# Counting edges on GpSimd, contiguous one-hots for broad windows and narrower adjacency sections in a four-layer graph network

### What does this kernel compute?

```python
h = jnp.maximum(_layernorm(x, axis=-1), 0.0)
x = x + _L0_gnn_ref(h, ...)     # two SAGE convolutions with a batchnorm between
h = jnp.maximum(_layernorm(x, axis=-1), 0.0)
x = x + _L1_gnn_ref(h, ...)     # SchNet filters: msg = xp[src] * W(edge_attr, edge_weight)
h = jnp.maximum(_layernorm(x, axis=-1), 0.0)
x = x + _L2_gnn_ref(h, ...)     # two relational layers: xt = einsum('nd,rde->rne'), msg = xt[rel, src]
h = jnp.maximum(_layernorm(x, axis=-1), 0.0)
x = x + _L3_gnn_ref(h, ...)     # msg = (h @ kernel)[src] * edge_weight, selu

# in every layer:          agg = segment_sum(msg, dst)
# in a SAGE convolution:   agg = segment_sum(x[src], dst)
#                          cnt = segment_sum(ones, dst)
#                          mean = agg / maximum(cnt, 1)
```

### Which lines change?

- The destination one-hots, the count matmuls and the 26th plane leave the build. GpSimd makes the counts: for each group four `tensor_scalar` one-hots of fp32, one add of the two chunks of each unit, and two adds into the count half of `agg` at a column from a register, each behind a wait for the one before. They stay counts per partition; `sage_hidden` sums them over partitions by a matmul with ones, and takes the reciprocal of that. The gather turn's counts are made with the identity in place of ones, to the same end.
- The inverse counts per node (`inv_count`), made in `sage_hidden` before, are made at the head of the second SAGE round.
- For windows of 12 columns and more (96 of the 192 groups) the pair one-hots are written by four `tensor_scalar` with the four chunks apart, each contiguous, in place of one `tensor_tensor` with the chunks interleaved; TensorE reads them contiguously.
- The 13 sections get widths of their own, 204 to 270 columns (3193 in sum), in place of 272 (3536 in sum); products, stores, loads and clears follow.
- The gather turn of round 1 is done behind section 0, not behind the build; GpSimd's counts begin behind it.

```diff
-SEC_COLS = 272
+SEC_COLS = (268, 252, 270, 247, 238, 267, 240, 261, 221, 230, 243, 252, 204)
+MOST_COLS = max(SEC_COLS)
...
+TALL_WIN = 12
+FIRST_BUILT = 1
...
-        ones_b = sb("ones_b", [P, P], bf16)
-        dst_hot = sb("dst_hot", [P, 2, A_WIN, GROUP], bf16)
+        ident_b = sb("ident_b", [P, P], bf16)
+        dst_hot = sb("dst_hot", [P, UNITS, UNIT_CHUNKS, A_WIN])
+        dst_sum = sb("dst_sum", [P, UNITS, A_WIN])
...
-                    def inverses(q):
+                    def totals(q):
                         t, n = QUADS[q]
-                        pe.wait_ge(capped_z.sem, capped_z.at(q + 1))
                         if q >= 2:
-                            pe.wait_ge(m_ready.sem, m_ready.at(q - 1))
-                        nc.tensor.matmul(ps[6 + q % 2][:, 0:n * P], ones[:, :], h_cols[:, 1, t * P:(t + n) * P], start=True, stop=True
+                            pe.wait_ge(capped_z.sem, capped_z.at(q - 1))
+                        nc.tensor.matmul(ps[6 + q % 2][:, 0:n * P], ones[:, :], agg[:, 1, t * P:(t + n) * P], start=True, stop=True
...
-                    def means(q):
-                        t, n = QUADS[q]
-                        cols = slice(t * P, (t + n) * P)
-                        dve.wait_ge(z_made.sem, z_made.at(q + 1))
-                        nc.vector.tensor_tensor(m_cols[:, cols], agg[:, 0, cols], ps[6 + q % 2][:, 0:n * P], ALU.mult
-                                                ).then_inc(m_ready.sem, 1)
...
-                        own = m_cols[:, t * P:(t + n) * P].rearrange("p (t c) -> p t c", c=P)
-                        link(nc.vector.tensor_tensor(own, agg[:, 1, t * P:(t + n) * P].rearrange("p (t c) -> p t c", c=P), eye, ALU.mult),
-                             chain_v, dve)
-                        link(nc.vector.tensor_reduce(inv_count[:, t:t + n], own, AX.X, ALU.add), chain_v, dve)
-                        link(nc.vector.tensor_scalar(inv_count[:, t:t + n], inv_count[:, t:t + n], 1.0, None, ALU.max), chain_v, dve)
-                        link(nc.vector.reciprocal(inv_count[:, t:t + n], inv_count[:, t:t + n]), chain_v, dve)
-                        inv = inv_count[:, t:t + n].rearrange("p (t o) -> p t o", o=1).broadcast_to([P, n, P])
-                        nc.vector.tensor_tensor(h_cols[:, 1, t * P:(t + n) * P].rearrange("p (t c) -> p t c", c=P), eye, inv, ALU.mult
-                                                ).then_inc(capped_z.sem, 1)
-                        if q >= 1:
-                            means(q - 1)
+                        cols = slice(t * P, (t + n) * P)
+                        dve.wait_ge(z_made.sem, z_made.at(q + 1))
+                        nc.vector.tensor_scalar(agg[:, 1, cols], ps[6 + q % 2][:, 0:n * P], 1.0, None, ALU.max).then_inc(capped_z.sem, 1)
+                        dve.wait_ge(capped_z.sem, capped_z.at(q + 1))
+                        link(nc.vector.reciprocal(agg[:, 1, cols], agg[:, 1, cols]), chain_v, dve)
+                        nc.vector.tensor_tensor(m_cols[:, cols], agg[:, 0, cols], agg[:, 1, cols], ALU.mult).then_inc(m_ready.sem, 1)
...
+        def own_inverses(dve):
+            for q, (t, n) in enumerate(QUADS):
+                eye = ident[:, :].rearrange("p (o c) -> p o c", o=1).broadcast_to([P, n, P])
+                own = h_cols[:, 1, 0:n * P].rearrange("p (t c) -> p t c", c=P)
+                link(nc.vector.tensor_tensor(own, agg[:, 1, t * P:(t + n) * P].rearrange("p (t c) -> p t c", c=P), eye, ALU.mult), chain_v, dve)
+                link(nc.vector.tensor_reduce(inv_count[:, t:t + n], own, AX.X, ALU.add), chain_v, dve)
...
+        def load_pieces(pos):
+            at = SPLIT * SEC_COLS[ORDER[pos - 2]] // SEC_COLS[ORDER[pos]]
+            return (0, at), (at, N_TILES)
...
-        def product_tiles(pe, r, pos, buffer, first, end):
+        def product_tiles(pe, pos, k, first, end):
             for t in range(first, end):
-                last = nc.tensor.matmul(PRODUCT[pos % 2][:, 0:SEC_COLS], h_rows[:, t, :], adj[buffer][:, t, :],
+                last = nc.tensor.matmul(PRODUCT[pos % 2][:, 0:SEC_COLS[k]], h_rows[:, t, :], adj[k][:, t, :],
                                         start=(t == 0), stop=(t == N_TILES - 1))
                 if t + 1 in (SPLIT, N_TILES):
                     last.then_inc(product_made.sem, 1)
...
+        def build_tensor(pe, sections):
+            for k in sections:
+                g0, n = SEC_GROUPS[k]
                 done = 0
                 for i in range(n):
                     g, w = g0 + i, window_of(g0 + i)
                     pe.wait_ge(pairs_ready.sem, g + 1)
                     for u in range(UNITS):
                         unit = g * UNITS + u
-                        bank = ADJ[unit % 4]
                         if unit >= 4:
                             pe.wait_ge(adj_added.sem, unit - 3)
                         for j in range(u * UNIT_CHUNKS, (u + 1) * UNIT_CHUNKS):
-                            nc.tensor.matmul(bank[:, 0:N_TILES * w], part_wide[g % 2][:, :, j], pair_wide[g % 2][:, 0:N_TILES * w, j],
-                                             start=(j % UNIT_CHUNKS == 0), stop=(j % UNIT_CHUNKS == UNIT_CHUNKS - 1))
-                        for j in range(u * UNIT_CHUNKS, (u + 1) * UNIT_CHUNKS):
-                            last = nc.tensor.matmul(bank[:, N_TILES * w:PLANES * w], ones_b[:, :], dst_hot[:, g % 2, 0:w, j],
+                            pairs = pair_hot[g % 2][:, j, 0:N_TILES * w] if w >= TALL_WIN else pair_wide[g % 2][:, 0:N_TILES * w, j]
+                            last = nc.tensor.matmul(ADJ[unit % 4][:, 0:N_TILES * w], part_wide[g % 2][:, :, j], pairs,
                                                     start=(j % UNIT_CHUNKS == 0), stop=(j % UNIT_CHUNKS == UNIT_CHUNKS - 1))
                         last.then_inc(adj_made.sem, 1)
...
-                hot(dst_hot[:, b, 0:w, :], dst_16, w)
                 hot(part_wide[b], part_16, P)
-                hot(pair_wide[b][:, 0:N_TILES * w, :], pair_16, N_TILES * w).then_inc(pairs_ready.sem, 1)
+                if w >= TALL_WIN:
+                    for j in range(GROUP):
+                        last = nc.vector.tensor_scalar(pair_hot[b][:, j, 0:N_TILES * w], iota_pair[:, 0:N_TILES * w],
+                                                       a_pair[:, g * GROUP + j:g * GROUP + j + 1], None, ALU.is_equal)
+                else:
+                    last = hot(pair_wide[b][:, 0:N_TILES * w, :], pair_16, N_TILES * w)
+                last.then_inc(pairs_ready.sem, 1)
...
-                    into = adj[section % 2][:, :, bass.ds(column, w)]
-                    nc.vector.tensor_tensor(into, into, ADJ[unit % 4][:, 0:PLANES * w].rearrange("p (t w) -> p t w", w=w), ALU.add
+                    into = adj[section][:, :, bass.ds(column, w)]
+                    nc.vector.tensor_tensor(into, into, ADJ[unit % 4][:, 0:N_TILES * w].rearrange("p (t w) -> p t w", w=w), ALU.add
...
-                dve.load([sec_columns[k % 2]], sec_col_i[0:1, g0 * UNITS:g0 * UNITS + 1])
-                column = dve.snap(sec_columns[k % 2], min_val=0, max_val=AGG - SEC_COLS)
-                dve.wait_ge(adj_added.sem, (g0 + n) * UNITS)
-                if k:
-                    dve.wait_ge(counts_added.sem, k)
-                into = agg[:, 1, bass.ds(column, SEC_COLS)]
-                nc.vector.tensor_tensor(into, into, adj[k % 2][:, N_TILES, :], ALU.add).then_inc(counts_added.sem, 1)
                 if k:
                     add_product(dve, 0, k - 1, k - 1)
...
+        def build_counts(pool):
+            for g in range(A_GROUPS):
+                w = window_of(g)
+                if g % 2 == 0:
+                    pool.load(unit_bases, unit_base_i[0:1, g * UNITS:(g + 2) * UNITS])
+                if g:
+                    pool.wait_ge(chain_g.sem, chain_g.at(2 * g))
+                for u in range(UNITS):
+                    for j in range(UNIT_CHUNKS):
+                        edge = g * GROUP + u * UNIT_CHUNKS + j
+                        last = nc.gpsimd.tensor_scalar(dst_hot[:, u, j, 0:w], iota_f[:, 0:w], dst_32[:, edge:edge + 1], None, ALU.is_equal)
+                last.then_inc(chain_g.sem, 1)
+                pool.wait_ge(chain_g.sem, chain_g.at(2 * g + 1))
+                if g:
+                    pool.wait_ge(counted.sem, g * UNITS)
+                nc.gpsimd.tensor_tensor(dst_sum[:, :, 0:w], dst_hot[:, :, 0, 0:w], dst_hot[:, :, 1, 0:w], ALU.add).then_inc(chain_g.sem, 1)
+                pool.wait_ge(chain_g.sem, chain_g.at(2 * g + 2))
+                for u in range(UNITS):
+                    unit = g * UNITS + u
+                    column = pool.snap(unit_bases[unit % 4], min_val=0, max_val=NODES)
+                    if u:
+                        pool.wait_ge(counted.sem, unit)
+                    into = agg[:, 1, bass.ds(column, w)]
+                    nc.gpsimd.tensor_tensor(into, into, dst_sum[:, u, 0:w], ALU.add).then_inc(counted.sem, 1)
...
         def zero(act, buffer, first, end):
```

(118 more changed lines are left out.)

35 lines of the change are left out of this document (17 added, 18 removed).

### Where does the old version spend its time?

How to read it: one execution, slowest core, us unless ns; L and a number is a source line. 1 busy time by engine, 2 the same in 40 slices (tenths; PEclk the granted TensorE clock), 3 DMA queues, 4 the chain that set the end, 5 groups by cost and what they waited for, 6 DMA issues and landing times. The chain is left out here.

```text
span 4150.0 us, 59303 instructions
## 1 busy us (share of the span) xinstructions
PE 2924.0 (70%) x14241; PEld 2181.4 (53%) x14241; DVE 2029.3 (49%) x6532; ACT 1239.1 (30%) x3060; POOL 2332.8 (56%) x2448
## 2 busy tenths in 40 slices
PE   2799989888888888876555556556655655555598
PEld 1455558666666666654444555444443434333376
DVE  7888742366666666663333333343343444444412
ACT  1012220222222222243333333433343444444310
POOL 3000000177777777735777777775577777777610
PEclk9999989878787778786555555566766666667698
DMA  3122207322222222223222222223322233322165
GB/s 84 68 102 102 101 24 276 131 74 72 74 72 72 74 72 72 74 91 102 53 52 53 52 86 52 86 52 122 113 86 85 56 93 93 100 86 85 45 225 187
DMA packets 130355, 373.59 MB, mean 90 GB/s; under 512 B 45057, under 2 KB 65384, under 8 KB 121794
## 3 DMA queue, kind: packets, MB, share of 16 engines
q0 software_dynamic: 76800, 157.44, 14.8%
q1 hardware_dynamic: 53442, 214.80, 14.1%
HBM read 261.10 MB, written 110.97 MB: 90 GB/s over the span
## 5 line engine op out<-in xcount | busy, mean ns | idle before, releaser
L1134 POOL DMA_INDIRECT rows<-rel_table,cur_idx x1568 | 1499.9, 957 | 604.0 <-issue 455.9
L1190 PE MATMUL ps<-onehot,rows 128*128 128x64 f32 x4800 | 927.4, 359 | 893.2 <-DMA rows<-rel_table,cur_idx 741.8
L1190 PEld LDWEIGHTS ps<-onehot,rows 128*128 128x128 f32 x4800 | 853.0, 267 | 1062.6 <-issue 769.4
L1296 ACT ACTIVATE h_cols<-m_cols,agg 128x128 bf16<-128x128 bf16 x2304 | 691.6, 387 | 1166.3 <-DVE m_cols L1411 1166.3
L1134 POOL DMA_INDIRECT rows<-table,cur_idx x832 | 793.7, 954 | 344.3 <-issue 235.3
L1379 DVE TENSOR_TENSOR agg<-agg,ps 128x64 f32 (+1 forms) x600 | 133.7, 223 | 920.7 <-PE ps L1190 905.1
L1222 PE MATMUL ps<-m_cols,h_cols 128*128 128x100 bf16 (+10 forms) x2304 | 473.6, 382 | 117.9 <-ACT h_cols L1296 117.8
L954 PE MATMUL ps<-adj_mem,h_rows 128*128 128x272 f32 x1950 | 492.1, 407 | 0.9 <-DVE adj_mem L1024 0.9
L1222 PEld LDWEIGHTS ps<-m_cols,h_cols 128*128 128x128 bf16 x2304 | 263.1, 130 | 281.2 <-issue 160.8
L954 PEld LDWEIGHTS ps<-adj_mem,h_rows 128*128 128x128 f32 x1950 | 371.5, 195 | 72.5 <-DVE adj_mem L1024 1.0
L1184 PE MATMUL ps<-sq_w,adj_mem 128*128 128x128 f32 x1584 | 407.0, 396 | 0.0
(11 more groups left out here) (197 smaller groups left out, 2536.3 us busy)
## 6 DMA issues: line engine op xcount, KB each, us to landing
sec_dram<-adj_mem SPq DMA_DIRECT2D x22, 3400.0 KB, 11.0
adj_mem<-sec_dram SPq DMA_DIRECT2D x22, 1768.0 KB, 6.9
adj_mem<-sec_dram SPq DMA_DIRECT2D x22, 1632.0 KB, 6.9
rows<-rel_table,cur_idx POOLq DMA_INDIRECT x1568
adj_mem<-in_attr_cols SPq DMA_DIRECT2D x204, 100.0 KB
rows<-table,cur_idx POOLq DMA_INDIRECT x832
rel_table<-h_cols SPq DMA_DIRECT2D x25, 512.0 KB, 2.6
rel_table<-m_cols SPq DMA_DIRECT2D x25, 512.0 KB, 2.6
```

What stands on the lines that cost most here:

```text
L1134: nc.gpsimd.indirect_dma_start(rows[:, s, j, :], None, source, bass.IndirectOffsetOnAxis(ap=cur_idx[:, s, j:j + 1], axis=0)).then_inc(gath ...
L1190: last = nc.tensor.matmul(into[:, 0:WIN], rows[:, s, j, :], hot[:, j, :], start=(j == 0), stop=(j == GROUP - 1))
L1296: last = nc.scalar.activation(weight_hot[m][:, p, j, :], part_hot[m][:, j, :], ACT.Copy, scale=a_weight[:, p, edge])
```

### What were the times without the change?

| | |
|---|---|
| time, median of 3 runs | 4151.01 us (4148.78 to 4151.7) |
| profiled execution: its own time | 4151.72 us |
| profiled execution: span | 4150.0 us |
| mean granted TensorE clock | 0.742 |
| busy: PE / DVE / POOL / ACT | 2924.0 / 2029.3 / 2332.8 / 1239.1 us |
| build of the adjacency and its products in round 1 | 82 to 548 us |
| first vector instruction of `sage_hidden` | 557.75 us |

### Did it help?

Change in run time: +2.3%.

The changed kernel takes 4249.12 us (median of 4; 4241.82 to 4251.37) against 4151.35 us: a ratio of 1.0233, 95% interval 1.0215 to 1.025. It is slower by 98 us.

| stretch (us) | before | after | difference |
|---|---|---|---|
| start to the hidden layer's first instruction | 557.7 | 668.8 | +111 |
| from there to its first normalized output | 35.3 | 43.4 | +8 |
| from there to round 2's last product | 183.9 | 170.6 | -13 |
| the rest, round 5's products in it | 3373.1 | 3357.0 | -16 |

A forecast was written before the change was run, and what follows sets the result against it. TensorE and VectorE together were taken to bound the build, with GpSimd becoming its bound after the change. Gains of 25 (build) + 29 (products) + 2 (means) = 56 us, and some chance of more, gave 4090 us, range 4035 to 4160.

The forecast's parts named there:

- a group of counts priced at 1.9 us: GpSimd's counts in the build: seven small instructions, three waits and register loads per group, so 85 + 192 x 1.9 = 450 us.
- The other side: GpSimd's counts need 2.5 us a group; build ends 85 + 480 us in, time about 4210 us; slower given 0.15.
- The means start 2 us sooner: Hidden layer, with the inverse counts per node moved to the second SAGE round: a gain of 2 us.
- The build without GpSimd: VectorE alone would need about 395 us for build and gather turn, against 476 before the change.
- the narrower sections: Products of rounds 2 and 5, bound by TensorE: 3193 columns for 3536 save 14.5 us each round, 29 us.

### Why was the prediction wrong?

The prediction was 4090 us, range 4035 to 4160, faster; the kernel took 4249.12 us against 4151.35. Main cause: the edge counts on GpSimd are a chain of 192 groups that begins at 158 us, takes 509 us and ends at 667 us, 169 us behind the rest of the build, with the hidden layer waiting for it. With this loop alone left out the kernel took 4063.94 us; with the counts back on TensorE and the rest of the change kept, 4085.46 us.

- **The step that failed: a group of counts priced at 1.9 us.** The reasoning up to it held: the counts can't begin before section 0 and the gather turn (76 us into the build, 85 forecast), the hidden layer waits for them, and GpSimd becomes the bound. But the price was 2.65 us, and 192 x 0.75 = 144 us is the error. The term that was mis-sized is the group's seven instructions: they had some 0.9 of the 1.9 us, taken from a 16-column memset of 0.112 us as 0.11 to 0.2 us an instruction, and three waits and the register loads had 1.0. In the chain of 509 us GpSimd was busy 397, which is 2.07 us a group, and 0.58 us a group lay between its instructions. So the instructions cost over twice their forecast, and it was luck that waits and loads, priced too high, made up for 0.4 us of it. A compare with a scalar of its own per partition takes 0.31 to 0.33 us with VectorE idle and 0.40 us beside it at 15 columns; an add takes 0.20 to 0.26 us. Four compares are 1.24 us of a group's 2.45 where VectorE is idle. A run with one subtraction and one compare over all four chunks, in place of four compares, took 113 us less, with twice the elements, and its group was busy 1.42 us: the cost goes mostly by instructions.
- **The other side was named and given 0.15.** It had 2.5 us a group and 4210 us, because instructions cost twice the memset's time or because the two engines hold each other up. Mostly it was the first: the adds, which have two operands and some a register address, cost about twice. But the compares, with one tensor, a scalar per partition and no register address, cost three times and are half of a group; neither side of the forecast had that price. With the counts begun 62 us sooner the hidden layer began only 41 us sooner, so the second reason has a share: some 38 us of the 509, an estimate from the rates beside and behind the build. Over 15 columns a compare took 0.40 us beside VectorE and 0.33 alone, and four of them took 1.40 us beside VectorE's one-hots and 1.23 beside its adds from PSUM. VectorE lost hardly anything: its build ended 2.5 us sooner without the counts. The Trainium skill (GPSIMD Engine Reference, Specifications) says that GpSimd's SBUF interfaces are shared with VectorE, with contention when VectorE runs in a 2-port performance mode or with two SBUF inputs. The trace agrees that some of VectorE's instructions slow GpSimd and others don't; it does not show the mode.
- **"The means start 2 us sooner" missed.** The hidden layer took 8 us longer to its first output (43.4 against 35.3 us). In place of reciprocals of 4 columns at 0.18 us it has six of 512 columns at 3.35 us, about 20 us of VectorE ahead of the means, where a multiplication of that size takes 0.69; less the instructions that fell away, VectorE is busy 37.9 us in this stretch where it was 27.8. TensorE's clock is not the cause: with the counts left out the mean granted clock there was 0.91, against 0.89 in the kernel before and 0.83 in the changed one, and the stretch still took 42.7 us. The Trainium skill (VectorE: DVE Perf Modes, First, the fixed hardware budget) says that a reciprocal is an iterated division; the trace agrees, with five times the time of a multiplication.
- **The build without GpSimd: 395 us forecast, 414 measured** (82 to 496 us in the run without the counts). The 395 doesn't follow from the terms given: VectorE's 379 us less 50 are 329, and the 476 us of build and gather turn less 50 are 426. VectorE's own work fell by less than those 50 us, to 353 us in this run with the gather turn in it. The four contiguous tensor_scalars were put at 0.2 us each and took 0.28 us without GpSimd's counts and 0.29 beside them, so VectorE gained nothing on the broad one-hots; with the counts back on TensorE it was busy 381 us, so the counts' one-hots and adds are worth 27. TensorE did gain: 0.26 us for 475 columns in place of 0.47.
- **Right: the narrower sections.** 14.5 us in each of two rounds was forecast; the stretch with round 2's products is 13 us shorter, and round 5's products, from the first matmul's start to the last one's, took 134.8 us in place of 148.7 (the rest of the kernel, with these, is 16 us shorter). All parts of the change but the counts are together worth 64 us, as the run with the counts on TensorE shows.

What stays open: the exact split of a GpSimd group's 2.65 us between its own instructions and VectorE's traffic, since the groups differ in width and no run had all 192 groups beside an idle VectorE.

### To carry to other kernels

Before work is moved to an idle engine, price its chain there by the number of instructions and by rows of the same kind of instruction, not by a memset, and add when it may begin: the sum has to end before the stage that waits for it. Ask too what the move can win: with the counts left out the kernel took 4063.94 us and with them on TensorE 4085.46, so even counts that cost nothing were worth some 21 us. Where small instructions cost by number, few wide ones over all chunks win even with more elements. And a change of several parts can hold a gain of 64 us under a loss of 164; undo one part at a time before the whole is dropped.

### What did the runs show of the hardware?

- GpSimd, fp32, 128 partitions, VectorE idle: a compare with a scalar per partition took 0.31 us at 19 columns, one with a constant 0.40 us at 76; a two-operand add took 0.22 us at 19 columns and 0.26 us at 38. Width counts for little at these sizes.
- On floats GpSimd's `tensor_tensor` does power, add, subtract and multiply, and no comparison; its `tensor_scalar` does compare.
- Four 15-column compares on GpSimd took 1.23 us beside VectorE's adds from PSUM or beside nothing, and 1.40 and 1.48 us in two groups that lay, wholly or by half, beside one-hots that VectorE wrote.
- An add on GpSimd at a column from a register waited 0.18 to 0.20 us for the instruction before it; instructions with fixed addresses followed within 0.1 us on the same kind of semaphore.
- A reciprocal on VectorE took 3.35 us for 512 fp32 columns and 0.95 us for 128.
- With GpSimd at work, four tensor_scalars of VectorE over 475 columns took 1.15 us on the mean (1.10 in six of ten groups, up to 1.29), and 1.10 us without; the build's end moved 2.5 us.
- A bf16 matmul on TensorE of 475 columns occupied 0.47 us with the four chunks interleaved in memory and 0.26 us with each chunk contiguous, at mean granted clocks of 0.94 and 0.92.
